# A twelve-stage decoder kernel: small stages merged and rewritten, decay powers moved into the first attention, another order at the attentions' ends

### What does this kernel compute?

```python
def _L0_attn_ref(x, decay_logit, out_scale, q_scale, k_scale):      # "mixing"
    scores = jnp.einsum('btv,bsv->bts', x * q_scale, x * k_scale)
    diff = pos[None, :] - pos[:, None]
    weights = sigmoid(decay_logit) ** jnp.maximum(diff - 1.0, 0.0) * (diff > 0)
    return jnp.einsum('bts,bsv->btv', scores * weights, x) * out_scale

def _forward(x, ...):                                               # mLSTM, 8 heads of 64
    xn = _layernorm(x, ln_g, ln_b)
    x_t, r_t = xn @ W_up_l.T + b_up_l, xn @ W_up_r.T + b_up_r
    x_c = jax.nn.silu(_causal_conv_feat(x_t, conv_w, conv_b))
    x_skip = x_c @ W_skip.T + b_skip
    # q, k and the gates i, f from x_c; v and o = sigmoid(..) from x_t
    h = o * hs                       # hs: gated causal linear attention, divided by its sum
    hn = _layernorm(h.reshape(Bs, Sl, H, HD), mh_g, mh_b).reshape(Bs, Sl, HID)
    return ((hn + x_skip) * jax.nn.silu(r_t)) @ W_down.T + b_down + x

def _L3_ffn_ref(x, g_info, W_qkv, W_proj, b_proj):                  # 16 heads of 16, REG = 5
    sim = ...                        # similarity of each row's q to a guide, scaled to 0..1
    pos = sim > 0.9
    x_pos, x_neg = masked_attn(pos), masked_attn(~pos)              # rows 0..4 are keys of both
    reg_out = (x_pos[:, :REG] + x_neg[:, :REG]) * 0.5
    tok_out = jnp.where(pos, x_pos[:, REG:], x_neg[:, REG:])
    return concat([reg_out, tok_out]) @ W_proj + b_proj
```

### Which lines change?

The stage `load` goes: its constants are made by GpSimd inside the first attention, whose own loads begin at once. A stage's closing barrier goes; its semaphores rest for one stage before they are used again. In the large attentions the key weights are loaded first, VectorE makes the first chunk's low parts (GpSimd did), the value weights are split before the first keys, and the context's row statistics are finished after the output's transposes. In the second attention two normalizations in a row become one, and gain and shift are applied to the transposed rows. The powers of the decay are computed by VectorE within steps of the first attention and kept for the mixing stage. In the mLSTM, sigmoids are written with tanh, one normalization serves two, copies go to ScalarE, the causal mask is folded into the exponent, products for o and skip come later, and loads are reordered. The linear attention's head masking and values move to ScalarE, ahead of its mask conversion. The last stage computes one softmax over all rows with the mask that each row needs, and a second one for the 5 rows alone.

```diff
 class Stage: __exit__
+        for sem in Stage.resting:
+            self.nc.release_semaphore(sem)
+        numbers = sorted(sem.num for sem in self.sems.values())
         self.nc.clear_and_free_semaphores(list(self.sems.values()))
-        self.nc.all_engine_barrier()
+        Stage.resting = [self.nc.alloc_semaphore(f"{self.name}_rests_{n}", num=n) for n in numbers]
...
 ProjectedAttention
-        for name, dst in (("wq", self.wq_raw), ("wk", self.wk_raw)):
+        for name, dst in (("wk", self.wk_raw), ("wq", self.wq_raw)):
...
+    def dve_first_parts(self, dve):
+        self.dve_weights(dve, self.wk, self.wk_raw, 1)
+        for c in range(DC):
+            dve.wait_ge(s.sem("c_high"), c + 1)
+            dve.tensor_tensor(self.ctx[1][:, 0, c, :], self.raw[:, c, :], self.ctx[0][:, 0, c, :].bitcast(F32),
+                              ALU.subtract).then_inc(s.sem("c_low"), 1)
...
             if self.side is not None and m < self.M:
                 self.side.dve_step(dve, *divmod(m, self.P))
-            if self.side is not None and m == self.M:
-                self.side.dve_rows_end(dve)
+            if self.decay is not None and m < self.M:
+                self.decay.dve_step(dve, *divmod(m, self.P))
...
     def pool(self, pool):
-        self.pool_context(pool, 0)
...
 stage_l0_xattn, vector
+            pa.dve_clear(dve)
+            side.dve_start(dve)
+            dve.wait_ge(s.sem("x_in"), 16)
             nx.dve(dve, link)
-            pa.dve_prepare(dve)
-            side.dve_start(dve)
+            pa.dve_first_parts(dve)
+            pa.dve_queries(dve)
             pa.dve(dve)
             pa.dve_outputs(dve)
+            side.dve_rows_end(dve)
             side.dve_end(dve, link)
...
 stage_l1_xattn, vector
-            n0.dve(dve, link, lat[:, :], x[:, :])
-            n1.dve(dve, link, lat[:, :], lat[:, :])
-            dve.wait_ge(s.sem("lg_in"), 16)
-            link(dve.tensor_tensor(lat[:, :], lat[:, :], lg[:, :], ALU.mult))
-            dve.wait_ge(s.sem("lb_in"), 16)
-            finish(dve, dve.tensor_tensor(lat[:, :], lat[:, :], lb[:, :], ALU.add), s.sem("lat"))
+            n0.moments(dve, link, x[:, :])
+            pa.norm_part(dve, 0, 0)
+            n0.rescale(dve, link, lat[:, :], x[:, :])
+            dve.sem_inc(s.sem("lat"), 1)
+            pa.norm_part(dve, 0, 1)
...
 class Decay: dve_step (7 powers in chunk 1, then one bit of the exponent a step in chunk 2)
+            link(dve.tensor_scalar(self.bit[:, :], self.steps[:, :], pr, 1, ALU.logical_shift_right, ALU.bitwise_and))
+            link(dve.tensor_scalar(dst[:, :], self.bit[:, :], self.dm1[:, pr:pr + 1], 1.0, ALU.mult, ALU.add))
+                dve.tensor_tensor(w[:, :], w[:, :], self.fac[:, :], ALU.mult).then_inc(s.sem("decay"), 2)
...
 stage_l0_attn, vector
-            for k in range(BITS):
-                link(dve.tensor_scalar(bit[:, :], steps[:, :], k, 1, ALU.logical_shift_right, ALU.bitwise_and))
...
-            dve.tensor_tensor(sw[:, :], ps_s[:, 0:T], w[:, :], ALU.mult).then_inc(s.sem("sw"), 1)
+            dve.tensor_tensor(sw[:, :], ps_s[:, 0:T], A["decay"][:, :], ALU.mult).then_inc(s.sem("sw"), 1)
...
 stage_l2_attn
+            pv.act(act, hd.qkv[:, 512:768])
+            hd.act_heads(act, A["head_mask"])
             keys.act_mask(act, raw, keys.late)
...
-            hd.dve_heads(dve)
...
 stage_l1_attn (mLSTM): sigmoid(z) = 1 / (1 + exp(-z)) goes, with its reciprocal over 128x512, three times
-                act.activation(tile[:, :], tile[:, :], ACT.Exp).then_inc(s.sem(name + "_exp"), 1)
-                link(dve.tensor_scalar(tile[:, :], tile[:, :], 1.0, None, ALU.add))
-                link(dve.reciprocal(tile[:, :], tile[:, :]))
+            act.activation(tc[:, :], xh[:, :], ACT.Tanh).then_inc(s.sem("tc"), 1)
+            dve.scalar_tensor_tensor(out=xc[:, :], in0=tc[:, :], scalar=1.0, in1=xh[:, :], op0=ALU.add,
+                                     op1=ALU.mult).then_inc(s.sem("xc"), 1)
...
 stage_l1_attn, tensor: "o" after the scores, "skip" after the values
-            dense(P[7][:, :], xtT, wts["o"]).then_inc(s.sem("o_ps"), 1)
-            dense(P[5][:, :], xcT, wts["skip"]).then_inc(s.sem("skip_ps"), 1)
+            pe.wait_ge(s.sem("dm"), 4)
+            dense(P[4][:, :], xtT, wts["o"]).then_inc(s.sem("o_ps"), 1)
             pe.wait_ge(s.sem("sd"), 2)
...
+            dense(P[5][:, :], xcT, wts["skip"]).then_inc(s.sem("skip_ps"), 1)
...
 stage_l3_ffn, vector
-            smp.dve(dve, link, scores, bp[:, :])
-            smn.dve(dve, link, scores, bn[:, :])
-            for i, sm in enumerate((smp, smn)):
-                sm.dve_sums(dve, link)
-                link(dve.tensor_scalar(cf[:, i, :], sm.l[:, :], wt[:, i:i + 1], None, ALU.mult))
+            link(dve.tensor_scalar(apart[:, :], ps_m[:, 128:256], own[:, 0:1], FAR, ALU.not_equal, ALU.mult))
+            def largest(g):
+                for h in range(4 * g, 4 * g + 4):
+                    dve.tensor_tensor_reduce(sm[:, h, :], hd.ps_h[g][:, (h % 4) * T:(h % 4 + 1) * T], apart[:, :], -1.0, far[:, :],
+                                             ALU.add, ALU.min, accum_out=negm[:, h:h + 1]).then_inc(s.sem("max"), 1)
+            def normal(g):
+                link(dve.reciprocal(l[:, gs], l[:, gs]))
+                link(dve.tensor_scalar(l[:, gs], l[:, gs], share[:, 0:1], None, ALU.mult))
+                dve.tensor_tensor(p[:, gs, :], p[:, gs, :], add_cols(l[:, gs], T), ALU.mult).then_inc(s.sem("p"), 1)
```

More of the change, by code:

```diff
@@ L766, in dve @@
         dve.wait_ge(s.sem("inverse"), 1)
[L767 removed]
+        for g in range(self.P // 4):
+            mine = slice(8 * g, 8 * g + 8)
+            dve.tensor_tensor(self.acc[:, mine, :], self.acc[:, mine, :], add_cols(self.l[:, mine], self.HD), ALU.mult).then_inc(s.sem("attended"), 1)
     def norm_part(self, eng, n, c):
@@ L815, in pool @@
             self.side.pool_start(pool)
+        if self.decay is not None:
+            self.decay.pool_start(pool)
         pool.wait_ge(s.sem("cleared"), 3)
@@ L821, in pool @@
                 self.side.pool_step(pool, n, pr)
+            if self.decay is not None:
+                self.decay.pool_step(pool, n, pr)
             pool.wait_ge(s.sem("alpha"), m + 1)
@@ L1062, in act_stats, with __init__, sp, act @@
             act.dma_start(self.A[name].rearrange("(t k) -> t k", k=128), self.rows[0:NT, 2, i * 128:(i + 1) * 128]).then_inc(s.sem("stats_out"), 16)
+class Decay:
+    BITS = 7
+    def __init__(self, s, A):
+        self.s, self.A = s, A
+        self.dl, self.dk, self.dm1 = s.sb("dl", [128, 1]), s.sb("dk", [128, self.BITS]), s.sb("dm1", [128, self.BITS])
+        self.steps, self.bit, self.fac = s.sb("steps", [128, T], I32), s.sb("bit", [128, T], I32), s.sb("fac", [128, T])
+    def sp(self, sp):
+        sp.dma_start(self.dl[:, :], self.A["L0_attn_decay_logit"].partition_broadcast(128)).then_inc(self.s.sem("dl_in"), 16)
+    def act(self, act):
+        s = self.s
+        act.wait_ge(s.sem("dl_in"), 16)
+        act.activation(self.dk[:, 0:1], self.dl[:, :], ACT.Tanh, scale=0.5).then_inc(s.sem("dl_tanh"), 1)
+    def pool_start(self, pool):
+        pool.iota(self.steps[:, :], [[-1, T]], base=-1, channel_multiplier=1).then_inc(self.s.sem("dl_steps"), 1)
+    def pool_step(self, pool, n, pr):
+        if (n, pr) == (3, 7):
+            s, w = self.s, self.A["decay"]
+            pool.wait_ge(s.sem("decay"), 2 * self.BITS)
+            pool.affine_select(out=w[:, :], in_=w[:, :], compare_op=ALU.is_gt, fill=0.0, base=0,
+                               pattern=[[-1, T]], channel_multiplier=1).then_inc(s.sem("decay_cut"), 1)
+    def dve_step(self, dve, n, pr):
+        s, dk, w = self.s, self.dk, self.A["decay"]
+        if (n, pr) == (1, 7):
+            link = linker(dve, s.sem("decay_steps"))
+            dve.wait_ge(s.sem("dl_tanh"), 1)
+            link(dve.tensor_scalar(dk[:, 0:1], dk[:, 0:1], 1.0, 0.5, ALU.add, ALU.mult))
+            for k in range(1, self.BITS):
+                link(dve.tensor_tensor(dk[:, k:k + 1], dk[:, k - 1:k], dk[:, k - 1:k], ALU.mult))
+            dve.tensor_scalar(self.dm1[:, :], dk[:, :], -1.0, None, ALU.add).then_inc(s.sem("decay"), 1)
+        if n == 2 and pr < self.BITS:
+            dve.wait_ge(s.sem("dl_steps"), 1)
+            dve.wait_ge(s.sem("decay"), max(1, 2 * pr))
+            link = linker(dve, s.sem("decay_bits"), 2 * pr)
+            link(dve.tensor_scalar(self.bit[:, :], self.steps[:, :], pr, 1, ALU.logical_shift_right, ALU.bitwise_and))
+            dst = w if pr == 0 else self.fac
+            link(dve.tensor_scalar(dst[:, :], self.bit[:, :], self.dm1[:, pr:pr + 1], 1.0, ALU.mult, ALU.add))
+            if pr > 0:
+                dve.tensor_tensor(w[:, :], w[:, :], self.fac[:, :], ALU.mult).then_inc(s.sem("decay"), 2)
+            else:
+                dve.sem_inc(s.sem("decay"), 1)
@@ L1106, in _ @@
             side.sp_small(sp)
+            decay.sp(sp)
             pa.sp(sp)
```

(104 more changed lines are left out.)

590 lines of the change are left out of this document (323 added, 267 removed).

### What does the profiler show before the change?

One profiled execution on the slowest core, in us unless ns is written; L12 is line 12 of the kernel. 1 busy time (PEld: TensorE's weight loads), 2 busy tenths in 40 slices (PEclk: granted clock), 3 DMA queues, 4 the chain that ended last, 5 costly groups with the idle time before them and its releaser, 6 DMA issues. The chain is left out here.

```text
span 2895.9 us, 68705 instructions
## 1 busy us (share of the span) xinstructions
PE 2611.0 (90%) x25956; PEld 2216.5 (77%) x25956; DVE 1712.4 (59%) x4344; ACT 1378.4 (48%) x2583; POOL 676.6 (23%) x894
## 2 busy tenths in 40 slices
PE   7999999999999999996869999999665779999973
PEld 6888888888888888875758888888454567888852
DVE  4566565665656655665855655555553457666526
ACT  4555555555555555543635655555200114555531
POOL 1323123230232302220134455542010110010100
PEclk9999999999999999997989999999877789999985
DMA  4011110111101111004620111110426543444210
GB/s 159 14 53 40 52 52 14 52 40 52 52 14 52 40 53 40 14 23 183 216 81 34 65 65 65 65 69 2 184 81 237 206 159 101 131 129 129 65 34 19
DMA packets 65112, 227.22 MB, mean 78 GB/s; under 512 B 12300, under 2 KB 22240, under 8 KB 59328
## 3 DMA queue, kind: packets, MB, share of 16 engines
q1 hardware_dynamic: 62128, 209.63, 21.2%
q0 software_dynamic: 2304, 8.39, 0.8%
q10 hardware_dynamic: 368, 4.92, 0.4%
HBM read 196.85 MB, written 26.05 MB: 77 GB/s over the span
## 5 line engine op out<-in xcount | busy, mean ns | idle before, releaser
L458 PE MATMUL l0x_psum<-l0x_fast 128*128 128x512 f32 x1764 | 433.4, 398 | 3.5 <-DVE l0x_fast L671 2.3
L458 PEld LDWEIGHTS l0x_psum<-l0x_fast 128*128 128x128 f32 x1764 | 324.0, 189 | 69.7 <-DVE l0x_fast L671 2.6
L593 ACT ACTIVATE l0x_sbuf<-l0x_sbuf 128x896 f32<-128x896 f32 x224 | 233.4, 1042 | 231.4 <-DVE l0x_sbuf L691 231.4
L1592 ACT ACTIVATE ahead<-l3x_psum 128x512 f32<-128x512 f32 x392 | 221.0, 597 | 200.3 <-PE l3x_psum L1533 193.6
L1660 DVE CUSTOM_DVE_ANT_0 l3x_sbuf<-l3x_psum,key_bias,l3x_sbuf 128x896 f32<-128x896 f32 x224 | 249.5, 1150 | 94.0 <-PE l3x_psum L1515 78.2
L438 PE MATMUL l0x_psum<-l0x_fast 128*128 128x448 f32 x1344 | 293.4, 368 | 4.9 <-POOL l0x_fast L790 4.8
L438 PEld LDWEIGHTS l0x_psum<-l0x_fast 128*128 128x128 f32 x1344 | 252.6, 189 | 29.8 <-issue 5.0
L691 DVE CUSTOM_DVE_ANT_0 l0x_sbuf<-l0x_psum,l0x_sbuf 128x896 f32<-128x896 f32 x224 | 249.0, 1149 | 21.6 <-PE l0x_psum L473 21.6
L823 POOL TENSOR_TENSOR l0x_sbuf<-l0x_sbuf 128x2 f32<-128x2 f32 x112 | 32.3, 289 | 897.0 <-ACT l0x_sbuf L610 897.0
L677 DVE TENSOR_TENSOR l0x_fast<-l0x_psum,l0x_fast 128x448 fp32r<-128x448 f32 x224 | 136.8, 616 | 138.5 <-ACT l0x_fast L568 138.5
L1531 PE MATMUL l3x_psum<-l3x_fast,key_bias 128*128 128x256 f32 x784 | 208.9, 296 | 0.7 <-DVE l3x_fast L1670 0.7
(11 more groups left out here) (703 smaller groups left out, 5314.9 us busy)
## 6 DMA issues: line engine op xcount, KB each, us to landing
ahead<-in_L_ffn_W SPq DMA_DIRECT2D x32, 1024.0 KB, 4.8
last_keys<-ctx_high SPq DMA_DIRECT2D x98, 224.0 KB, 3.3
l0x_sbuf<-in_ctxT SPq DMA_DIRECT2D x14, 896.0 KB, 6.2
l0x_sbuf<-in_ctx_rows SPq DMA_DIRECT2D x14, 896.0 KB, 4.5
ctx_high<-l0x_fast SPq DMA_DIRECT2D x14, 896.0 KB, 7.8
ctx_low<-l0x_fast SPq DMA_DIRECT2D x14, 896.0 KB, 10.3
soon<-in_ctxT SPq DMA_DIRECT2D x14, 896.0 KB, 5.0
ahead<-in_ctx_pairs SPq DMA_DIRECT2D x56, 224.0 KB, 3.6
```

What stands on the lines that cost most here:

```text
L458: mm = pe.matmul(ps[:, :], x[:, c, t * T:(t + 1) * T], weights[w][:, c, :], start=(j == 0), stop=(j == len(products) - 1))
L593: act.activation(self.p[:, (2 * m + a) % 4, 0:width], self.sm[:, a, 0:width], ACT.Exp, scale=-1.0, bias=self.negm[:, n % 2, 2 * pr + a:2 * ...
L1592: act.activation(p[:, u % R, :, :, :].rearrange("p h a t -> p (h a t)"), ps_t[slot["tiles", u]][:, :], ACT.Exp).then_inc(s.sem("p"), 1)
```

### How long did it take before?

| what | us |
|---|---|
| time, median of 3 runs | 2902.53 (2902.0 to 2906.33) |
| time of the profiled execution / its span | 2897.6 / 2895.9 |
| busy in the span: TensorE, VectorE, ScalarE, GpSimd | 2611.0 (90%), 1712.4 (59%), 1378.4 (48%), 676.6 (23%) |
| first attention: VectorE's maximum over scores, line 691, x224: busy / idle just before, ended by TensorE | 249.0 / 21.6 |
| first attention, from the launch to its last write of x | 0 to 1317.5 |
| mixing, first VectorE operation to the last | 1319.05 to 1334.3 |
| second attention | 1462.5 to 2057.9 |
| mLSTM | 2059.3 to 2136.9 |
| linear attention | 2239.2 to 2271.5 |
| last stage, from its weights' DMA to its last write of x | 2821.6 to 2892.3 |

### What was predicted before the run?

The prediction took the attention steps as bound by TensorE, with the gain at the attentions' ends and in small stages. Its terms, 4.5+2+6+7.7-2+6+23+30, summed to about 77 us: 2826 us, range 2806 to 2848.

### Did it help?

New time over old: 0.9717, so faster.

The changed kernel takes 2821.27 us, the median of 4 runs (2818.76 to 2822.25). The kernel before, beside it, took 2902.27 us (2900.97 to 2906.33). The ratio is 0.9717, with a 95% interval of 0.97 to 0.9734, so the change takes off 81 us. The profiled execution took 2818.76 us and its span is 2817.1 us, 78.8 us shorter than the span before.

The account below looks back on a forecast made before the run.

Parts of the forecast that it names:

- The way to be slower: Large attentions: new start order or decay work makes TensorE wait about 0.5 us in 172 steps, about 2911 us; slower 0.03.
- Last stage: forecast 30: Last stage: one softmax shared with ScalarE, about 13 us, replaces two on VectorE, starting earlier with less after: about 30 us.
- some 6: Last stage: the one softmax starts some 6 us earlier, within the about 30 us.
- mLSTM: forecast 23: mLSTM stage: three 3.35 us reciprocals, and output and skip products ahead of the keys' queue, go or move: about 23 us.
- Gaps: forecast 6: Twelve gaps like the 1.56 us after the first attention lose perhaps 0.5 us each: 6 us.
- First attention: forecast 4.5 + 2 - 2: First attention: earlier loads and VectorE subtraction give about 4.5 us, the end about 2; some 2 return as decay work.
- some 2 come back as VectorE work: Of the mixing stage's about 7.7 us for decay powers, some 2 us return as VectorE work inside the attention.
- Second attention: forecast 6: Second attention: one normalization and its row scaling (3.7 us) go, the context's preparation is interleaved: about 6 us.
- Mixing stage: forecast 7.7: Mixing stage: TensorE's 8.89 us idle before its scores, waiting for decay powers, shrinks: about 7.7 us.
- Linear attention: forecast 0: Linear attention: gains nothing, since its mask conversion on ScalarE now ends last.

Follow-up runs that it names:

- the second profile: Profile of the changed kernel run again with no edit, as reference for the kernels that undo or move one part: 2820.24 us, ratio 0.9717.

### Why was the prediction right, and which of its terms were off?

**The main cause.** The change made the kernel 81 us faster (2902.27 to 2821.27 us, ratio 0.9717, 0.97 to 0.9734) because it shortened the stretches in which one engine works alone while TensorE waits, and left the large attentions' steps, but for one step of each, as they were. Most of it is three parts, each shown by putting that part alone back into the changed kernel: with the old last stage the kernel took 34.0 us more (2854.25), with the old mLSTM stage about 18.6 us more (2838.46), with the barrier at each stage's end 14.4 us more (2834.61). The mixing stage (14.8 to 7.1 us) and the two attentions' ends (4.3 and 4.4 us) are read from the two traces only; they weren't undone by themselves. All of these together are 83.4 us, 2 more than the whole, so that the parts overlap a little or are that uncertain.

**The forecast of 2826 us was 4.7 us too high**, 77 us of gain against 81. That the sum came this close is partly luck: its terms missed by up to 8 us each, some too high and some too low. The statement that it stood on, that the steps are bound by TensorE and the time lies in the stages around them, was borne out: VectorE's maximum over the scores takes 249.0 us in both kernels and waits for TensorE 21.6 us before and 20.6 after.

**The way to be slower did not come.** The prediction's rival was a new wait of about 0.5 us of TensorE in each of the 172 steps, 86 us in all. After the change TensorE waits 1.1 us in all 1,344 key products of the first attention (4.9 before). The decay's work did produce such a wait, but in one step: 2.65 us. In the second attention one step also waits longer than before (below), 4.09 us for 2.44.

**Last stage: forecast 30, measured 33.5 by the trace and 34.0 by putting the old stage back.** The mechanism was right: 31.65 us on VectorE for two softmaxes, one after the other, became 9.1 us. The term was mis-sized at its middle: about 13 us had been allowed for the new softmax. The earlier start (7.3 us against "some 6") and the shorter end (3.6 us) add the rest.

**mLSTM: forecast 23, measured 19.4 by the trace and 18.6 by the run.** The forecast took it from three reciprocals on VectorE and from the products for o and skip ahead of the keys' queue. The chain did lose its three reciprocals of 3.35 us each, and the keys' queue starts 12.8 us earlier in its stage. But 5.2 of these 12.8 us are won ahead of the stage's first products, where one normalization now serves two and a wait of VectorE for a transfer (2.63 us) is gone; the forecast had no term for that. The products for skip had stood at the end of the queue, not ahead of it, and 3.4 us more are won between the queue's start and the transposes ahead of the scores. What the step missed on the other side is the place to which the products for o were moved: they run between the scores and the values, take 6.64 us and end at 2076.3 us, when the values could have started soon after 2071.7. Of the 16.2 us that the stage was ahead at the scores, 3.3 were given back there. The granted clock was 0.50, the lower of its two levels (1.2 of 2.4 GHz), from 2069.0 to 2075.7 us, and the eight products of 512 columns took 6.64 us; the eight for skip right behind the values took 3.65 us at 1.00. In the 12.9 us before the fall TensorE had been busy without a break by the profile (120 products, 12.90 of 12.90 us), at 1.00. Whether another place for the o products would win this back wasn't tried.

**Gaps: forecast 6, measured 7.8 between the stages in the two traces, 14.4 when the barrier alone is put back.** Of the 14.4, 9.9 us lie in the gaps, 1.8 behind the last write of x, and the rest is not explained. About 0.5 us had been set for each of twelve; eleven gaps went from 1.5 to 2.7 us each to 0.9 to 1.1, but for the one behind the linear attention, which grew from 1.7 to 2.4.

**First attention: forecast 4.5 + 2 - 2, measured 4.3 in the first profile and 2.0 in a second one of the same kernel, by errors that cancel.** The keys start 4.2 us earlier, close to the 4.5, but the lead at the first maximum was 6.6 us: the value weights, split by ScalarE and VectorE between the first keys and the first scores before (23.88 to 29.25 us), are now split from 15.76 to 22.62 us, and the forecast had no term for that (read from the two timelines, not tested). The end gave 3.3 us, not 2. Against that, the decay's work on VectorE cost about 5 us, not some 2, and a drift over the steps took another 0.5. The step that failed is "some 2 come back as VectorE work": it priced the added operations by their own length, and the loss came from where they stand. Two of them, usually 0.21 and 0.29 us, took 4.13 and 4.06 us beside GpSimd operations of 4.05 and 4.02 us, and around that place the lead fell from 6.6 to 1.5 us: TensorE waited 2.65 us, and behind the wait its granted clock was 0.50 from 280.4 to 283.7 us. In the second profile the clock was 0.50 from 280.6 to 287.3 us, and the lead was gone (-0.2 us); that is most of the difference between 4.3 and 2.0. With the decay's bits moved to other steps, and the same work done, the granted clock stayed at 1.00 there, and the kernel took 5.6 us less (2814.67 against 2820.24 us) and none of the 7 calls took over 0.212 us. The Trainium skill, page "SBUF — State Buffer", section "Who interferes with whom", says that VectorE and GpSimd share a pair of ports under an exclusive lock and that VectorE's tensor_scalar can be among those that need it, in which case whoever comes second waits the other's whole instruction. By that rule a VectorE operation that comes second should end just after GpSimd's, and the trace agrees (270.65 to 274.78 us against 270.65 to 274.70).

**Second attention: forecast 6, measured 4.4 (3.4 in the second profile).** The start did give the 6 us: the keys begin 4.2 us earlier in their stage, although VectorE stands 1.87 us waiting for the transfer of the context's gain and shift columns, and the first maximum 6.2 us earlier (21.6 us after the stage's first statistics, 27.9 before). The step that failed is that this lead would last. The second chunk's context is normalized by GpSimd, which a transfer of the row statistics releases; that began only 4.5 us earlier in the stage, so TensorE now waits 4.09 us for the second chunk's keys where it had waited 2.44, and from there to the last maximum the lead is 4.6 us. The rows after, then those before:

```profile
1468.50 1.15 DVE L718 CUSTOM_DVE_ANT_0 l1x_sbuf<-l1x_psum,l1x_sbuf 128x896 f32<-128x896 f32 x1 [0.23 <-PE l1x_psum L484]
1468.86 2.13 POOL L805 TENSOR_TENSOR soon<-soon 128x896 f32<-128x896 f32 x1 [13.20 <-DMA soon<-ctx_rstd]
...
1482.03 1.08 PE L505 MATMUL l1x_psum<-ident,l1x_sbuf 128*128 128x128 f32 x4 [4.09 <-DVE l1x_fast L704]
```

```profile
1489.05 2.13 POOL L776 TENSOR_TENSOR soon<-soon 128x896 f32<-128x896 f32 x1 [4.73 <-DMA soon<-ctx_rstd]
1490.39 1.15 DVE L691 CUSTOM_DVE_ANT_0 l1x_sbuf<-l1x_psum,l1x_sbuf 128x896 f32<-128x896 f32 x1 [0.22 <-PE l1x_psum L473]
...
1502.28 0.63 PE L494 MATMUL l1x_psum<-ident,l1x_sbuf 128*128 128x128 f32 x4 [2.44 <-DVE l1x_fast L677]
```

**Mixing stage: forecast 7.7, measured 7.7. Linear attention: forecast 0, measured 0.1.** The second is worth a look, since its x is ready 0.8 us sooner and the time still stays the same. Rows of the timeline after, from ScalarE's head masking to the start of the next stage:

```profile
2212.89 4.78 ACT L1973 ACTIVATE l2a_sbuf<-l2a_sbuf,head_mask 128x128 f32<-128x128 f32 x16
2217.57 3.45 ACT L1514 ACTIVATE key_bias<-l2a_sbuf 128x896 fp32r<-128x896 int32 x4
...
2227.08 0.42 DVE L2048 TENSOR_TENSOR x<-x,l2a_psum 128x256 f32<-128x256 f32 x1 [1.28 <-PE l2a_psum L218]
2228.26 0.95 ACT L1514 ACTIVATE key_bias<-l2a_sbuf 128x896 fp32r<-128x896 int32 x1 [0.62 <-DMA l2a_sbuf<-in_mask_ik]
...
2229.52 0.43 DVE L139 BATCH_NORM_STATS2 l2f_sbuf<-x 128x6 f32<-128x256 f32 x1 [2.01 <-PEq L58]
```

The head masking comes first on ScalarE; the mask conversion (line 1514) begins behind it and ends at 2229.2, after x at 2227.5, and the next stage begins when it has ended. The masking is not the whole of it: six of the ten conversions also wait for their own transfers, 2.5 us together, and by that sum the last would have ended at 2226.7 without them, before x. The 0.8 us are spent in the gap.

### What carries over to other kernels?

In a kernel whose large stages are bound by one engine, look for the time in the small stages and price them by their chain, operation by operation; such a sum held here to within 5 us of 81, with terms that missed by up to 8 us one way and 4 the other. A lead won at a stage's start lasts only if what prepares the next chunk starts earlier too: 6.2 us became 4.6 in the second attention. Work put onto an engine with idle time isn't priced by its own length alone: look at what the other engine of the pair VectorE and GpSimd does at that moment, and put short VectorE operations where GpSimd has no long one. And whatever is moved off a chain comes to stand somewhere: check that its new place isn't ahead of another chain's next link on the same engine.

### What did the runs show of the hardware?

- Some short VectorE operations beside a long GpSimd one last as long as that one does: 4.13 us instead of 0.21 beside 4.05 us, and in the mLSTM 1.10 us for a 128x2 operation beside 1.09 us on GpSimd (the same line takes 0.17 us over 128x8 later in the stage). They followed the length of the one operation that they met: beside GpSimd's seven 128x256 operations (line 1059, 3.80 us in all, 0.54 each), the same two took 0.27 and 0.50 us. All of these read and write SBUF. Operations that read PSUM were not held: with the decay's bits moved, the keys' subtraction (0.62 us) and the maximum (1.15 us) kept their times beside the same GpSimd operations of 4.06 and 4.05 us. The rows of the timeline after, first the mLSTM, then the earlier step of the first attention:

```profile
2040.28 1.09 POOL L3034 TENSOR_SCALAR_AFFINE_SELECT mls_sbuf<-mls_sbuf 8x1024 f32<-8x1024 f32 x1 [0.16 <-POOL mls_sbuf L3032]
2040.29 1.10 DVE L153 TENSOR_SCALAR mls_sbuf<-mls_sbuf 128x2 f32<-128x2 f32 x1
...
263.13 3.80 POOL L1059 TENSOR_SCALAR l0x_sbuf<-l0x_sbuf 128x256 f32<-128x256 f32 x7 [2.63 <-DVE l0x_sbuf L1005]
263.49 0.27 DVE L1141 TENSOR_SCALAR l0x_sbuf<-l0x_sbuf 128x128 int32<-128x128 int32 x1
263.80 0.50 DVE L1143 TENSOR_SCALAR l0x_sbuf<-l0x_sbuf 128x128 f32<-128x128 int32 x1
```

- One meeting of all engines more at each of the stages' ends cost 14.4 us over the kernel, of which 9.9 us are seen in eleven gaps, about 0.9 us each.
- In the mLSTM TensorE's granted clock fell to 0.50 from 2069.0 to 2075.7 us although the profile shows the engine without idle time in the 12.9 us before. Stretches of the kernel after (the columns are the length, the busy time and count of TensorE, its weight loads, VectorE, ScalarE and GpSimd, then the granted clock, the DMA share and GB/s): from the keys' queue to the scores, the o products, the skip products.

```profile
2056.00:2068.90 12.90, 12.90 (x120) 12.16 (x118) 7.10 (x24) 1.58 (x5) 0.00 (x0) 1.00 1.02 414
2069.00:2075.70 6.70, 6.70 (x12) 3.32 (x13) 1.62 (x4) 0.40 (x1) 0.00 (x0) 0.50 0.90 379
2078.00:2081.70 3.70, 3.68 (x10) 1.42 (x9) 3.32 (x12) 0.42 (x1) 0.00 (x0) 1.00 0.00 0
```
